# One expert number per load in the token stage, and the last four blocks' roots and rows off GpSimd

### What does this kernel compute?

```python
# second layer: token experts, 2 of 8 for each of 2,048 tokens
probs = softmax(h_flat @ router_w)
gates, idx = top_k(probs, 2); gates = gates / gates.sum(-1, keepdims=True)
hid = relu(einsum('nd,edf->nef', h_flat, exp_w1) + exp_b1)
eout = einsum('nef,efd->ned', hid, exp_w2) + exp_b2
x = x + einsum('ned,ne->nd', eout, combine)
# third layer: one expert of 8 for each sample
h = gelu(einsum('bsh,bhi->bsi', x, Wi[expert_idx]) + bi_b)
r = einsum('bsi,bih->bsh', h, Wo[expert_idx]) + bo_b + x
y = (r - mean(r)) * rsqrt(var(r) + 1e-12) * g_b + be_b
# fourth layer: each group of four numbers is turned by the sample's two angles
out = turn(y, theta, phi)
```

### Which lines change?

ScalarE and TensorE load one expert number for each block of the token stage instead of 13 at once; SyncE keeps its loads of 13. For the last four blocks (18 to 21) ScalarE takes square roots and VectorE their reciprocals, in the place of GpSimd's powers: three columns together, then the last. VectorE finishes blocks 16 and 17 at the end of step 18, not in step 19. Of the last four blocks' rows, SyncE writes block 18 and half of block 19, ScalarE the other ten samples, GpSimd none.

```diff
+ALONE = 4
-FINISH = {7: (0,), ..., 17: (7,), 19: (8,)}
+FINISH = {7: (0,), ..., 17: (7,)}
...
             def weights1(b, r):                                   # ScalarE
-                if b % CHUNK == 0:
-                    some[:] = registers(ON_ACT, bexi[0:1, b:min(b + CHUNK, NB1)], E - 1)
-                e = some[b % CHUNK]
+                e = act.value_load(bexi[0:1, b:b + 1], min_val=0, max_val=E - 1)
...
             def down(b, r):                                       # TensorE
-                if b % CHUNK == 0:
-                    some[:] = registers(ON_PE, bexi[0:1, b:min(b + CHUNK, NB1)], E - 1)
-                e = some[b % CHUNK]
+                e = pe.value_load(bexi[0:1, b:b + 1], min_val=0, max_val=E - 1)
...
-            power_of(NB2 - 2)                                     # GpSimd
-            rows_out(NB2 - 4)
-            power_of(NB2 - 1)
-            rows_out(NB2 - 2)
+            rows_out(NB2 - ALONE - 2)
...
-            act.wait_ge(yo_ready, NB2 // 2 + 1)                   # ScalarE
+            act.wait_ge(ve2_ready, NB2 // 2)
+            act.activation(sd2[:, 0:3], ve2[:, NB2 - ALONE:NB2 - 1], ACT.Sqrt).then_inc(sd2_ready, 1)
+            half = SPT * (NB2 - ALONE + 1) + SPT // 2
+            samples = nc.values_load_multi_w_load_instructions(samp[0:1, half:SPT * NB2], (ON_ACT,))[1]
+            act.wait_ge(ve2_ready, NB2 // 2 + 1)
+            act.activation(sd2[:, 3:4], ve2[:, NB2 - 1:NB2], ACT.Sqrt).then_inc(sd2_ready, 1)
+            for k, sample in enumerate(samples, SPT // 2):
+                j, q = NB2 - ALONE + 1 + k // SPT, k % SPT
+                if q == 0 or k == SPT // 2:
+                    act.wait_ge(yo_ready, j - (NB2 - ALONE + 1) + (NB2 - ALONE) // 2 + 1)
                 act.dma_start(out[bass.ds(sample, 1), :, :].rearrange("s t d -> (s t) d"),
...
+                if j == NB2 - ALONE:                              # VectorE
+                    finish(j // 2 - 1)
                 if j == NB2 - 2:
+                    dve.wait_ge(sd2_ready, 1)
+                    dve.reciprocal(rs2[:, NB2 - ALONE:NB2 - 1], sd2[:, 0:3]).then_inc(rs2_ready, 2)
                     finish(NB2 // 2 - 2)
             finish_of(NB2 - 2)
+            dve.wait_ge(sd2_ready, 2)
+            dve.reciprocal(rs2[:, NB2 - 1:NB2], sd2[:, 3:4]).then_inc(rs2_ready, 1)
             summed(NB2 - 1)
```

More of the change, by code:

```diff
@@ L46 @@
 CHUNK = 13
-FINISH = {7: (0,), 8: (1,), 10: (2,), 11: (3,), 12: (4,), 13: (5,), 15: (6,), 17: (7,), 19: (8,)}
+FINISH = {7: (0,), 8: (1,), 10: (2,), 11: (3,), 12: (4,), 13: (5,), 15: (6,), 17: (7,)}
 TURN_LATE = 2
@@ L267, in cond_seq_kernel @@
         ve2, rs2 = (sb(n, [P, NB2]) for n in ("ve2", "rs2"))
+        sd2 = sb("sd2", [P, 4])
         YF = 3 * NT + P
@@ L331, in cond_seq_kernel @@
          up_ps, hidA_sb, hidB_sb, down_ps, es_ready, x2_ready, xT2_ps, xT2_sb, up2_ps, hid2_sb, down2_ps,
-         ve2_ready, rs2_ready, yo_ready, x_half, b_stats, b_aggr, n_yg, n_sum, turned, half_stored) = map(sem, """
+         ve2_ready, rs2_ready, yo_ready, x_half, b_stats, b_aggr, n_yg, n_sum, turned, sd2_ready, half_stored) = map(sem, """
          ld_uv ld_ids ld_small ld_w2 ld_w1 ld_wo ld_rows consts act_own dve_own pool_own gs_zero gs_gram gram_ready
@@ L339, in cond_seq_kernel @@
          row_T_ps row_T_sb up_ps hidA_sb hidB_sb down_ps es_ready x2_ready xT2_ps
-         xT2_sb up2_ps hid2_sb down2_ps ve2_ready rs2_ready yo_ready x_half b_stats b_aggr n_yg n_sum turned half_stored""".split())
+         xT2_sb up2_ps hid2_sb down2_ps ve2_ready rs2_ready yo_ready x_half b_stats b_aggr n_yg n_sum turned sd2_ready half_stored""".split())
         hg_ready = [sem(f"hg_ready{i}") for i in range(RING)]
@@ L446, in _, with out_of_block, samples_of @@
             blocks(NB1, step1)
[L448 to L452, removed]
+            def out_of_block(j, samples):
+                sp.wait_ge(yo_ready, min(j // 2, NB2 // 2 - 1) + 1)
+                for q, sample in enumerate(samples):
                     sp.dma_start(out[bass.ds(sample, 1), :, :].rearrange("s t d -> (s t) d"),
                                  yo[q * T:(q + 1) * T, j, :], bounds_check="skip_entire_dma").then_inc(yo_stored, 16)
[L456 to L460, removed]
+            def samples_of(j, n):
+                return nc.values_load_multi_w_load_instructions(samp[0:1, SPT * j:SPT * j + n], (ON_SP,))[1]
+            for j in range(1, NB2 - ALONE, 2):
+                out_of_block(j, samples_of(j, SPT))
+            here = samples_of(NB2 - ALONE, SPT + SPT // 2)
+            out_of_block(NB2 - ALONE, here[0:SPT])
+            out_of_block(NB2 - ALONE + 1, here[SPT:])
+            sp.wait_ge(yo_stored, 16 * (SPT * (NB2 - ALONE) // 2 + SPT + SPT // 2))
+            sp.wait_ge(half_stored, 16 * (SPT // 2 + 2 * SPT))
+            sp.wait_ge(last_stored, 16 * ((NB2 - ALONE) // 2))
         @block.gpsimd
@@ L662, in _ @@
                     power(2, 2)
-            def power_of(j):
-                pool.wait_ge(ve2_ready, NB2 // 2 + j - (NB2 - 2))
-                pool.tensor_tensor(rs2[:, j:j + 1], ve2[:, j:j + 1], mhalf[:, 0:1], ALU.pow).then_inc(rs2_ready, 1)
             rows_out(0)
@@ L674, in _ @@
             rows_out(8)
-            for m in range(5, NB2 // 2 - 2):
+            for m in range(5, (NB2 - ALONE) // 2 - 1):
                 rows_out(2 * m)
                 power(m + 1, 1)
-            power_of(NB2 - 2)
-            rows_out(NB2 - 4)
-            power_of(NB2 - 1)
-            rows_out(NB2 - 2)
+            rows_out(NB2 - ALONE - 2)
         @block.scalar
@@ L801, in _ @@
             act.wait_ge(cst2_ready, 1)
-            some = []
             def hidden(b, r):
@@ L873, in _ @@
                 hidden2(j + 1, (j + 1) % RING)
-            last = NB2 - 1
-            samples = nc.values_load_multi_w_load_instructions(samp[0:1, SPT * last + SPT // 2:SPT * (last + 1)], (ON_ACT,))[1]
-            act.wait_ge(yo_ready, NB2 // 2 + 1)
-            for q, sample in enumerate(samples, SPT // 2):
+            act.wait_ge(ve2_ready, NB2 // 2)
[8 more added lines that the diff above has]
+                    act.wait_ge(yo_ready, j - (NB2 - ALONE + 1) + (NB2 - ALONE) // 2 + 1)
                 act.dma_start(out[bass.ds(sample, 1), :, :].rearrange("s t d -> (s t) d"),
-                              yo[q * T:(q + 1) * T, last, :], bounds_check="skip_entire_dma").then_inc(half_stored, 16)
+                              yo[q * T:(q + 1) * T, j, :], bounds_check="skip_entire_dma").then_inc(half_stored, 16)
         @block.tensor
```

### Where does the old version spend its time?

The page is one execution under the profiler, slowest core; times in us unless marked ns, Lnnn a source line. Parts: engine busy times, 40 slices in busy tenths (PEclk is TensorE's granted clock), DMA queues, the critical chain, the costliest instruction groups (busy, mean ns, idle before and its releaser), DMA issues.

```text
span 275.1 us, 5874 instructions
## 1 busy us (share of the span) xinstructions
PE 215.2 (78%) x1481; PEld 185.4 (67%) x1481; DVE 180.9 (66%) x774; ACT 122.6 (45%) x386; POOL 131.8 (48%) x214
## 2 busy tenths in 40 slices
PE   3758879896999387999799979976836987699910
PEld 2136564296978146999699979976736877599910
DVE  4968865579385993777577747736107789588750
ACT  2324443543522633654646455623314356477700
POOL 4577777002361037454344525354745767455360
PEclk9965555557996567999999999997785999999975
DMA  0169149984533202444334333466333335345110
GB/s 14 39 163 302 43 132 316 341 218 106 135 102 87 76 10 67 106 102 104 87 86 110 96 86 94 104 122 164 98 86 86 105 117 148 109 129 171 25 38 0
DMA packets 38373, 31.14 MB, mean 113 GB/s; under 512 B 7043, under 2 KB 30893, under 8 KB 38341
## 3 DMA queue, kind: packets, MB, share of 16 engines
q1 hardware_dynamic: 32612, 19.75, 26.5%
q0 software_dynamic: 3136, 6.30, 8.5%
q10 hardware_dynamic: 2592, 4.72, 5.7%
HBM read 23.54 MB, written 7.60 MB: 113 GB/s over the span
## 4 chain that ended last, share of the span: by engine, by line
PE 54%; POOL 11%; DVE 11%; issue 10%; another core or an unknown queue 4%; ACT 4%; DMA 2%; ACTq 1%; POOLq 1%; SPq 0%; DVEq 0%
PE bank L1089 19%; PE bank L1111 13%; POOL big L512 6%; PE bank L1156 5%; PE bank L972 3%; PE bank L1013 2%; PE bank L1083 2%; ACT hid L852 2%; DVE late L1433 2%; PE bank L1016 1%; PE bank L1153 1%; PE bank L1006 1%; PE bank L1132 1%; ACTq L858 1%
## 5 line engine op out<-in xcount | busy, mean ns | idle before, releaser
L616 POOL DMA_INDIRECT hg<-h_rows,map x39 | 37.0, 950 | 48.8 <-PE bank L1083 36.4
L1111 PE MATMUL bank<-w,hid 128*128 x312 | 43.5, 285 | 3.8 <-issue 2.4
L1089 PE MATMUL bank<-hgT,ws 128*128 128x128 f32 x312 | 42.7, 281 | 2.0 <-DVE hgT L1491 2.0
L1111 PEld LDWEIGHTS bank<-w,hid 128*128 128x128 f32 x312 | 39.9, 201 | 4.6 <-issue 4.5
L630 POOL DMA_INDIRECT big<-expert_rows,lohi x32 | 31.5, 985 | 23.2 <-issue 7.8
L1089 PEld LDWEIGHTS bank<-hgT,ws 128*128 128x128 f32 x312 | 39.1, 197 | 2.2 <-DVE hgT L1491 2.2
L811 ACT ACTIVATE hid<-bank,bh 128x128 f32<-128x128 f32 x78 | 24.3, 363 | 35.8 <-PE bank L1089 23.9
L852 ACT ACTIVATE hid<-bank,bh 128x128 f32<-128x128 f32 x88 | 25.1, 372 | 17.9 <-remote 11.3
L1499 DVE TENSOR_SCALAR hid<-bank,bh 128x128 f32<-128x128 f32 x78 | 23.7, 346 | 9.6 <-PE bank L1089 3.5
L1156 PE MATMUL bank<-wo,hid 128*128 x176 | 25.3, 290 | 5.5 <-issue 4.5
L823 ACT ACTIVATE ws<-w 128x512 f32 x39 | 24.4, 629 | 9.1 <-issue 8.9
(11 more groups left out here) (345 smaller groups left out, 410.8 us busy)
## 6 DMA issues: line engine op xcount, KB each, us to landing
ws<-in_L_cond_Wi_dram ACTq DMA_DIRECT2D x18, 256.0 KB
b2blk<-in_L_cond_exp_b_dram SPq DMA_DIRECT2D x39, 64.0 KB
expert_rows<-es SPq DMA_DIRECT2D x39, 64.0 KB
expert_rows<-es SPq DMA_DIRECT2D x9, 256.0 KB
w<-in_L_cond_exp_w_dram SPq DMA_DIRECT2D x1, 2048.0 KB, 14.9
gb<-in_L_cond_gamma_dram SPq DMA_DIRECT2D x22, 64.0 KB, 3.7
gb<-in_L_cond_beta_dram SPq DMA_DIRECT2D x22, 64.0 KB, 3.8
h_rows<-big SPq DMA_DIRECT2D x4, 256.0 KB, 2.3
```

Source lines behind the costliest of these rows:

```text
L616: pool.indirect_dma_start(out=hg[:, b % RING, :], out_offset=None, in_=hdram, in_offset=bass.IndirectOffsetOnAxis(ap=map1[:, b:b + 1], axi ...
L1089: last = mm(ps[2 + 2 * (c // 2) + u][:, c % 2 * P:(c % 2 + 1) * P], ws[:, w, c * P:(c + 1) * P], rows, start=True, stop=True)
L1111: last = mm(ps[6 + u][:, 0:D], hid[:, u, c, :], w2[:, bass.ds(e, 1), c, :], start=(c == 0), stop=(c == FC - 1))
```

### How fast was the old version?

| | before |
|---|---|
| timed, median of 3 runs | 277.12 us (277.05 to 281.19) |
| profiled execution | 276.88 us |
| its span | 275.1 us |
| TensorE busy | 215.2 us (78%) |
| VectorE busy | 180.9 us (66%) |
| ScalarE busy | 122.6 us (45%) |
| GpSimd busy | 131.8 us (48%) |
| mean granted clock of TensorE | 0.827 |

### What was predicted before the run?

The prediction took TensorE's chain to set the pace in the token stage, with GpSimd's last power and write at the end. It summed 277.1 - 4.8 (stops and slow products) - 0.1 to about 272.2 us, range 270.4 to 275.2 us.

### What happened to the run time?

Run time went down by 3.9%.

The changed kernel takes 269.29 us, the median of 10 runs (266.12 to 271.98), beside 278.75 us for the kernel before (277.05 to 281.19, also 10 runs). The ratio is 0.9612, with a 95% interval of 0.9557 to 0.9667: about 10.8 us less. This ratio and those of the experiments go by the faster runs of each kernel, within 1.5% of its fastest, which leaves out four of the ten after (270.35 to 271.98 us) and none before; by the two medians the gain is 9.5 us, 3.4%. The profiled execution of the changed kernel took 271.92 us and is one of its longer ones; it comes to the token stage 3.7 us later than the profile of before, in code that the change leaves alone. So the stages are compared here each from its own start, and not by their place in the span.

The account below looks back on a forecast made before the run.

Parts of the forecast that it names:

- The stops at the loads of 13: Token stage, TensorE: stops at the second and third loads, 3.8 us, plus slow products, 4.8 us removed by the change.
- slow products: Token stage: after each stop TensorE's next eight products take 1.15 us instead of 0.89 us, 1.0 us together.
- The price of a single load: Token stage, each block: about 0.25 us per load, hidden by TensorE's sequencer running ahead and ScalarE's idle time; counted as nothing.
- The way to the other side: Token stage: single loads wait for the engine's queue to drain, adding 11 us, about 283 us; slower by over 2%: 0.08.
- The end: Program's end: GpSimd's last write at 266.81 us gives way to ScalarE's last issue at 266.3 to 266.8 us; gain 0 to 0.5 us.
- the table load for the root: Last blocks, ScalarE: its table load for the square root falls into idle time; no separate size given.

### Why was the prediction wrong?

The forecast was 272.2 us, range 270.4 to 275.2 us, most likely within 2%; the kernel takes 269.29 us, where the kernel before took 278.75 us (3.4% less by these medians, 3.9% by the ratio of 0.9612). The direction and one of the two halves were right; the other half, the end of the program, was put at 0 to 0.5 us and gave 5.3 us. The forecast started from 277.1 us, the median of the three runs known then. From 278.75 us the same terms would have given 273.9 us, 4.6 us too high, so that it came within 2.9 us is in part luck.

**The main cause.** The gain has two parts of like size. With the single loads alone the kernel took 273.63 us, 1.5% (4.1 us) under the kernel before; with the change to the last four blocks alone it took 272.38 us, 1.9% (5.3 us) under it. The first removes four stops of TensorE in the token stage. The second takes GpSimd out of the end of the program early, so that the drain with which it closes, some 9 us long, runs while the others still work: from VectorE's last finish to the end of the span it was 9.2 us, and is now 3.7 us.

**The stops at the loads of 13: right.** I added up two stops at each of the second and third loads, 3.8 us, and 1.0 us of slow products after them, 4.8 us in all. After the change TensorE runs a block every 1.89 us without a gap, and was busy for 40.0 us of the stretch from 130 to 170 us, in place of 36.2 us. The whole of the stage became 5.0 us shorter, and by the run with the single loads alone the gain is 4.1 us (1.4 to 6.8 us by its interval). With the loads of 13 put back into the changed kernel, 3.7 us of stops were back. I had laid the shorter stops to ScalarE's load and the longer to TensorE's; the two engines' loads were only ever changed together, so that split is not shown.

**The price of a single load: nothing, as forecast, though the size was off.** I took 0.25 us for each. The load takes TensorE 0.30 us, and with its register work and bounds check 0.47 us. It still hides: no wait of TensorE is left from 118 to 182 us. The sequencer has the time for it. In the kernel before, the third load of 13 began at 160.3 us, 2.1 us before the products queued ahead of it ended (162.45 us), and took 3.2 us; the stop behind it was 1.35 us. The way to the other side that I named, loads that wait for the queue to empty, at 11 us, did not come about. The Trainium skill, "DMA: Bandwidth & Descriptors", section "Latency and other measured facts", states a floor of about 600 ns for `tensor_load`; here the load itself took 0.30 us on TensorE and 0.32 us on ScalarE, so the measurement decides.

**The end: the step that failed.** I set GpSimd's last write (ending at 266.81 us) beside ScalarE's last issue (which I put at 266.3 to 266.8 us) and called the difference the gain, 0 to 0.5 us. That took, without saying so, the 8.3 us from there to the end of the span as a fixed close that follows whichever engine is last. It is not: 8.1 us of it were GpSimd's own drain, and with the change to the last four blocks alone the kernel was 5.3 us faster. The record stood in the trace of before, a drain of 9,664 ns on GpSimd's queue beside 8 ns on ScalarE's and 7 ns on SyncE's, and SyncE's longest wait at the end, 6.7 us, all rows being stored. ScalarE in fact issued until 269.11 us, 2.3 us later than I had put it: the last finish came 0.8 us later, and the issues went on for 2.6 us behind it where I had left 0.6 to 1.1 us. The kernel was faster all the same, for the end came 1.1 us behind ScalarE's last issue, where it had come 8.3 us behind GpSimd's last write.

**What the drain counts from.** Behind GpSimd's last instruction of any kind it lasts about 8 us. In the kernel before and the one after it ended 8.1 and 8.0 us behind an indirect write. With only the last powers put back on GpSimd it ended 7.9 us behind the last power, 11 us behind the last indirect write, and the kernel took 270.89 us. With only the rows of blocks 18 and 20 put back on GpSimd it ended 8.1 us behind the last write (274.27 us). With one cleared column of 0.10 us, which nothing needs, put at the end of GpSimd's work, it ended 7.9 us behind that, and the kernel took 273.18 us. So the whole gain needed both halves of the move, the powers and the rows. Either left on GpSimd makes SyncE wait again at the end, 4.1 us for the powers and 6.1 us for the rows. The earlier finish of blocks 16 and 17 was part of every run with the new end, and what it gives alone was not tried. The Trainium skill, "VectorE: DVE Perf Modes", section "The DRAIN you can't avoid", gives about 12 ns on all five engines for the drains of the runtime's own preamble and postamble. The drains here stand on a line of the kernel, and only ScalarE's 8 ns and SyncE's 7 ns are of that size: VectorE's took 0.36 to 0.39 us, TensorE's 0.72 to 0.81 us and GpSimd's 8.0 to 9.7 us. Why GpSimd needs 8 us stays open; every kernel run here had issued indirect DMAs earlier, and none without them was tried.

**What the roots themselves gave.** Next to nothing: VectorE's last finish came 3.4 us behind TensorE's last product, in place of 3.5 us. With the powers left on GpSimd and only the rows taken off it, the finish came 2.8 us behind. So the roots are slower by 0.6 us than GpSimd's powers would then be, and pay only because they let GpSimd finish early. I had said that the table load for the root would fall into idle time: it ran from 261.82 to 263.10 us, and the root waited 0.6 us for it, as the variance was there at 262.54 us.

### What carries over to other kernels?

Before pricing the last microseconds, read each engine's closing drain and who waits at the last line: the engine that ends last in its work isn't the one that sets the end if another closes slowly. In this program GpSimd needs to be done about 8 us before the others, so its last tasks are worth handing over even to an engine that takes longer for them, and one small late instruction on it costs nearly what a late row write does (waits of 5.2 and 6.1 us). The later batches of 13 register loads took 2.9 us on ScalarE and 3.2 us on TensorE and stopped TensorE; one load for each block, 0.3 us, stopped nothing.

### What was not expected of the hardware?

- GpSimd's drain at the end of the program: 7.9 to 8.1 us behind its last instruction in seven kernels, whether that was an indirect write, a power of 0.56 us or a cleared column of 0.10 us.
- The loads of 13 took 1.0 to 1.3 us for block 0 and 2.7 to 3.2 us for blocks 13 and 26, on SyncE too (1,004 against 2,676 and 2,701 ns), while 22 numbers took 1.75 to 2.13 us. Single ones took 0.30 us on TensorE in the median, 0.49 us at most. What makes the later loads of 13 slow was not tried.
- From the first to the last of ScalarE's ten small row DMAs it took 4.0 us, 0.40 us for each, waits for rows included.
